# A front by halves of x, and contexts with the values as weights

### Which function is being tuned?

```python
x = x + xattn(layernorm(x), ctx, ctx, q_w, ..., o_b)
x = x + ffn(layernorm(x), gate_w, w_gate, ..., sw_down)
# xattn: each query p sees the keys p-64..p that exist
e = exp(scores - max); probs = e / sum(e)
ctx = einsum('bhqw,bhqwd->bhqd', probs, v_win)     # then @ o_w.T + o_b
# ffn
scores = softmax(x @ gate_w.T); topk_w, topk_i = top_k(scores, 2)
g = silu(x @ w_gate) * (x @ w_up); y = sum of combine * (g @ w_down) + shared
```

### What does the change do?

Front. The first weights' gate and up columns load by themselves on SyncE's queue, in the place of the values, which go to ScalarE's queue; the repeated far context (`ctx2T`) is no longer loaded but made by ScalarE. The first x group is turned, split and multiplied by halves of 256 columns. Tiles 0 to 2 are normalised by ScalarE, not VectorE, with GpSimd's reciprocal roots; turning them and the queries move behind `up(2)` and `gate(3)`.

Contexts. The values are the weights (a block of 32 columns for four heads, with zeros) and the turned probabilities stream; a second set of weights of ones gives the denominators for every feature. Each product writes one of four groups of 32 output rows. The context comes out turned already, so `turn_ctx` goes.

```diff
-AW, AW_W = columns(ctxT=NB * S_CTX, kw=D, kws=D, bias=6, gw=E, vw=D, ctx2T=NB * R2, qw=D, qws=D, ow=D)
+AW, AW_W = columns(ctxT=NB * S_CTX, kw=D, kws=D, bias=6, gw=E, vw=D, qw=D, qws=D, ow=D)
...
-        vpair = sb("vpair", [P, NB, H2, 2, DH + 1])
+        vblk = sb("vblk", [P, NB, H2, 2 * PAIR])
+        ones = sb("ones", [P, 2, 2 * PAIR])
...
-        W_LOADS = [(0, 1), (1, 3), (3, 6), (6, 10), (10, NCH)]
+        W_LOADS = [(0, 0, 2 * P), (1, 2 * P, 2 * CW), (2, 2 * CW, 4 * CW), (4, 4 * CW, 6 * CW), (6, 6 * CW, 10 * CW),
+                   (10, 10 * CW, NCH * CW)]
...
             sp.dma_start(c1_sb[:], c1).then_inc(ld_c1, 16)
-            sp.dma_start(attw_sb[:, AW_PARTS[1]:AW_PARTS[2]], attw[:, AW_PARTS[1]:AW_PARTS[2]]).then_inc(ld_values, 16)
+            sp.dma_start(w_cols[:, 0:2 * P], wall_cols[:, 0:2 * P]).then_inc(ld_w[0], 16)
...
             act.dma_start(attw_sb[:, AW_PARTS[0]:AW_PARTS[1]], attw[:, AW_PARTS[0]:AW_PARTS[1]]).then_inc(ld_keys, 16)
-            act.dma_start(w[:, 0:1, :], wall[:, 0:1, :]).then_inc(ld_w[0], 16)
+            act.dma_start(attw_sb[:, AW_PARTS[1]:AW_PARTS[2]], attw[:, AW_PARTS[1]:AW_PARTS[2]]).then_inc(ld_values, 16)
+            act.dma_start(w_cols[:, 2 * P:2 * CW], wall_cols[:, 2 * P:2 * CW]).then_inc(ld_w[1], 16)
...
+            def first_high(h):
+
+                pe.wait_ge(xT_hi_ready, h + 1)
+                for j, dst in enumerate((gate_ps, up_ps[0])):
+                    nc.tensor.matmul(dst[:, HALVES[h]], w_hi[:, 0, j * P:(j + 1) * P], xT_hi[:, 0, HALVES[h]],
+                                     start=True, stop=False, skip_group_check=True)
...
-                        turned = near[:, 4 * t + 2 * part + j // 2, 2 * (j % 2):2 * (j % 2) + 2, :].rearrange("q h k -> q (h k)")
+                        turned = near[:, 4 * t + j, 2 * part:2 * part + 2, :].rearrange("q h k -> q (h k)")
...
                 elif part < 2:
-                    for j in range(4):
-                        n = 4 * part + j
-                        last = nc.tensor.matmul(ctx_ps[t][:, 2 * n * (DH + 1):2 * (n + 1) * (DH + 1)],
-                                                probT[:, p % 2, j * P:(j + 1) * P], vpair[:, t, n].rearrange("r e d -> r (e d)"),
-                                                start=(n == 0), stop=False, skip_group_check=True)
+                    for at in (0, DC):
+                        for j in range(4):
+                            stationary = vblk[:, t, 2 * j + part, :] if at == 0 else ones[:, part, :]
+                            last = nc.tensor.matmul(dst[32 * j:32 * j + 32, at:at + P], stationary, probT[:, p % 2, j * P:(j + 1) * P],
+                                                    start=(part == 0 and at == 0), stop=False, skip_group_check=True)
...
-            def turn_ctx(t):
-                r = ATT_ROWS[t]
-                pe.wait_ge(cn_ready, t + 1)
-                nc.tensor.transpose(ctx_ps[t][:, TC:TC + r], cn[0:r, t, :], ident[0:r, 0:r]).then_inc(cT_ps, 1)
...
-            turn_x(0)
+            turn_x(0, 0, 2)
             project_far()
+            turn_x(0, 2, 4)
             pe.wait_ge(w_hi_ready, 1)
-            pe.wait_ge(xT_hi_ready, 1)
-            nc.tensor.matmul(gate_ps[:, :], w_hi[:, 0, 0:P], xT_hi[:, 0, :], start=True, stop=False)
-            nc.tensor.matmul(up_ps[0][:, :], w_hi[:, 0, P:2 * P], xT_hi[:, 0, :], start=True, stop=False)
+            first_high(0)
             pe.wait_ge(pool_gw, 1)
-            logits(0)
-            pe.wait_ge(xn1_ready, 1)
...
+            logits(0, 0, 2)
+            first_low(0)
+            first_high(1)
+            logits(0, 2, 4)
+            first_low(1)
```

More of the change, by code:

```diff
@@ L82 @@
 H2 = H // 2
+PAIR = 2 * DH
 R2 = H2 * NK2
@@ L128, in build @@
         sd = sb("sd", [P, NT + 4])
+        shift = sb("shift", [P, 3])
         xn = sb("xn", [P, NT + 3, D])
@@ L144, in build @@
         probT = sb("probT", [P, 2, 4 * P])
-        rden = sb("rden", [P, 3, H])
-        cn = sb("cn", [P, 3, D])
+        rden = sb("rden", [P, 3, P])
+        cv = sb("cv", [P, 3, P])
         cT = sb("cT", [P, 3, P])
@@ L190, in build, with split_cols @@
         ld_spread = [sem(f"ld_spread{i}") for i in range(len(PIECES) + 1)]
-        W_LOADS = [(0, 1), (1, 3), (3, 6), (6, 10), (10, NCH)]
+        W_LOADS = [(0, 0, 2 * P), (1, 2 * P, 2 * CW), (2, 2 * CW, 4 * CW), (4, 4 * CW, 6 * CW), (6, 6 * CW, 10 * CW),
+                   (10, 10 * CW, NCH * CW)]
+        w_cols, wall_cols = w[:].rearrange("p c n -> p (c n)"), wall.rearrange("p c n -> p (c n)")
+        w_split = [w_[:].rearrange("p c n -> p (c n)") for w_ in (w_hi, w_lo)]
+        def split_cols(c):
+            return slice(2 * P * min(c, 1) if c < 2 else c * CW, 2 * P if c == 0 else (c + 1) * CW)
         ld_w = [sem(f"ld_w{i}") for i in range(len(W_LOADS))]
@@ L234, in x_tile, with x_bank @@
             return xob[:, t + int(t >= OB), :]
+        def x_bank(g, cols):
+            return bank[3] if g == 0 and cols == HALVES[1] else att[0]
         def gate_bank(m):
-            if m in (1, 3):
-                return att[1]
-            if m == EXP_UNIT:
+            if m == 1:
+                return att[0]
+            if m in (2, EXP_UNIT):
                 return att[1]
@@ L350, in block_last_values @@
                 pool.wait_ge(v_ready, 1)
[L351 to L355, removed]
+                m8 = cc["m8"][0:R2, :, None]
+                nc.gpsimd.tensor_copy(ones2[:], m8.to_broadcast([R2, H2, DH]))
+                nc.gpsimd.tensor_tensor(vbd2[:].rearrange("r b j (h d) -> r (b j) h d", h=H2),
+                                        v2[:].rearrange("r b (j h d) -> r (b j) h d", j=2, h=H2),
+                                        m8[:, None, :, :].to_broadcast([R2, 2 * NB, H2, DH]), ALU.mult).then_inc(v2_ready, 1)
             def scale_hidden(m):
@@ L416, in weights_high, with xT_high @@
             def weights_high(c):
[L417 to L423, removed]
+                firsts = [load[0] for load in W_LOADS]
+                if c in firsts:
+                    act.wait_ge(ld_w[firsts.index(c)], 16)
+                nc.scalar.copy(w_split[0][:, split_cols(c)], w_cols[:, split_cols(c)]).then_inc(w_hi_ready, 1)
+            def xT_high(g, cols=slice(0, GT), n=3):
+                act.wait_ge(xT_ps, n)
+                nc.scalar.copy(xT_hi[:, g, cols], x_bank(g, cols)[:, cols]).then_inc(xT_hi_ready, 1)
             def xrT_copy():
@@ L434, in values @@
                     rows_ = slice(KEY2 * e, KEY2 * e + KEY2)
-                    pairs = value_ps[rows_, 0:NB * D].rearrange("k (n e d) -> k n e d", e=2, d=DH)
-                    last = nc.scalar.copy(vpair[rows_, :, :, e, 0:DH].rearrange("k b j d -> k (b j) d"), pairs[:, :, e, :])
+                    for a in range(2):
+                        cols = slice(PAIR * a + DH * e, PAIR * a + DH * e + DH)
+                        heads = value_ps[rows_, 0:NB * D].rearrange("k (n c) -> k n c", c=2 * PAIR)
+                        quads = vblk[rows_].rearrange("k b (j a) c -> k (b j) a c", a=2)
+                        last = nc.scalar.copy(quads[:, :, a, cols], heads[:, :, cols])
                 last.then_inc(v_ready, 1)
@@ L481, in scale_rows, with repeat_far_ctx, xn1_rows, xn1T_copy @@
                 for i, t in enumerate(tiles):
-                    act.wait_ge(xn_centred, n + i)
+                    act.wait_ge(xn_centred, n - 1 + i)
                     nc.scalar.activation(xn[:, t, :], xn[:, t, :], ACT.Copy, scale=rstd[:, t:t + 1]).then_inc(xn_scaled, 1)
+            def repeat_far_ctx():
+                act.wait_ge(ld_keys, 16)
+                last_ctx = aw["ctxT"].rearrange("p (b k) -> p b k", b=NB)[:, :, None, KEY2:S_CTX]
+                nc.scalar.copy(far_ctx[:].rearrange("p (b h k) -> p b h k", b=NB, h=H2),
+                               last_ctx.to_broadcast([P, NB, H2, NK2])).then_inc(far_ctx_ready, 1)
+            def xn1_rows():
+                act.wait_ge(shift_ready, 1)
+                for t in range(3):
+                    last = nc.scalar.activation(xn[:, NT + t, :], x_tile(t), ACT.Identity, bias=shift[:, t:t + 1],
+                                                scale=rstd[:, NT + t:NT + t + 1])
+                last.then_inc(xn1_ready, 1)
+            def xn1T_copy():
+                act.wait_ge(xn1T_ps, 1)
+                nc.scalar.copy(xn1T[:], down_ps[0][:, 0:NQ]).then_inc(xn1T_ready, 1)
             def deviation(a, b, n):
@@ L494, in _ @@
             deviation(5, 7, 2)
+            repeat_far_ctx()
             weights_high(0)
[L496 to L499, removed]
+            for h, cols in enumerate(HALVES):
+                xT_high(0, cols, h + 1)
             weights_high(1)
+            nc.scalar.activation(sd[:, NT + 1:NT + 2], sd[:, NT:NT + 1], ACT.Exp)
             weights_high(2)
             route_exp(0)
-            act.wait_ge(xn1T_ps, 1)
-            nc.scalar.copy(xn1T[:], down_ps[0][:, 0:NQ]).then_inc(xn1T_ready, 1)
-            weights_high(3)
```

(131 more changed lines are left out.)

78 lines of the change are left out of this document (30 added, 48 removed).

### Where does the old version spend its time?

How to read it: one execution, slowest core, us unless ns; L and a number is a source line. 1 busy time by engine, 2 the same in 40 slices (tenths; PEclk the granted TensorE clock), 3 DMA queues, 4 the chain that set the end, 5 groups by cost and what they waited for, 6 DMA issues and landing times.

```text
span 91.0 us, 1451 instructions
## 1 busy us (share of the span) xinstructions
PE 84.9 (93%) x435; PEld 63.5 (70%) x435; DVE 76.0 (84%) x163; ACT 56.5 (62%) x108; POOL 57.5 (63%) x55
## 2 busy tenths in 40 slices
PE   4977999999998999999999999899999999999960
PEld 1346667758665789888767788587787787887750
DVE  3395899999999998798779957898939869999990
ACT  0624998897486999426717376997244474468600
POOL 0206099678997899698949890000069999499500
PEclk9999999999999999999999999999999999999999
DMA  2989994039960000000000000002899300000003
GB/s 34 327 240 406 417 409 159 7 77 374 416 165 20 0 0 0 0 0 7 0 0 0 4 0 0 0 4 59 275 361 348 124 0 0 0 0 0 0 0 115
DMA packets 4055, 9.89 MB, mean 109 GB/s; under 512 B 576, under 2 KB 2368, under 8 KB 3792
## 3 DMA queue, kind: packets, MB, share of 16 engines
q1 hardware_dynamic: 3184, 8.75, 27.3%
q10 hardware_dynamic: 864, 1.05, 3.4%
HBM read 9.25 MB, written 0.56 MB: 108 GB/s over the span
## 4 chain that ended last, share of the span: by engine, by line
PE 75%; DVE 12%; DMA 6%; issue 2%; SPq 1%; ACT 1%; DVEq 0%
PE bank L906 12%; PE bank L865 10%; PE bank L867 9%; PE bank L866 9%; PE bank L913 6%; DMA attw_sb<-attw 6%; DVE hid_lo L728 3%; PE trio L865 2%; PE trio L867 2%; PE trio L866 2%; PE trio L1014 2%; PE bank L1014 2%; PE trio L986 2%; DVE raw L721 1%; DVE prob L675 1%
## 5 line engine op out<-in xcount | busy, mean ns | idle before, releaser
L366 POOL TENSOR_TENSOR hid<-raw,spread 128x512 f32<-128x512 f32 x22 | 34.3, 1576 | 15.1 <-DMA spread<-comb_rows 11.7
L728 DVE TENSOR_TENSOR hid_lo<-hid,hid_hi 128x512 fp32r<-128x512 f32 (+1 forms) x27 | 27.0, 1001 | 0.1
L334 POOL TENSOR_TENSOR w_lo<-w,w_hi 128x384 fp32r<-128x384 f32 x14 | 15.5, 1110 | 4.6 <-ACT w_hi L419 4.5
L464 ACT ACTIVATE sg<-bank 128x512 f32<-128x512 f32 (+1 forms) x18 | 10.7, 596 | 11.8 <-PE bank L867 11.8
L866 PE MATMUL bank<-xT_lo,w_hi 128*128 128x512 f32 (+1 forms) x44 | 17.4, 396 | 0.0
L721 DVE TENSOR_TENSOR raw<-sg,bank 128x512 f32<-128x512 f32 x22 | 15.0, 680 | 2.9 <-ACT sg L464 1.5
L865 PE MATMUL bank<-xT_hi,w_hi 128*128 128x512 f32 (+1 forms) x42 | 17.4, 413 | 0.0
L867 PE MATMUL bank<-xT_hi,w_lo 128*128 128x512 f32 (+1 forms) x44 | 17.4, 394 | 0.0
L471 ACT CAST hid_hi<-hid 128x512 fp32r<-128x512 f32 (+1 forms) x27 | 16.6, 616 | 0.9 <-POOL hid L366 0.6
L906 PE MATMUL bank<-hid_hi,w_hi 128*128 128x512 f32 (+1 forms) x26 | 10.7, 412 | 0.0
L913 PE MATMUL bank<-hid_lo,w_hi 128*128 128x512 f32 (+1 forms) x26 | 10.4, 402 | 0.0
(11 more groups left out here) (188 smaller groups left out, 142.7 us busy)
## 6 DMA issues: line engine op xcount, KB each, us to landing
spread<-comb_rows SPq DMA_DIRECT2D x2, 1024.0 KB, 8.5
w<-wall SPq DMA_DIRECT2D x2, 768.0 KB, 9.3
spread<-comb_rows SPq DMA_DIRECT2D x2, 768.0 KB, 5.5
spread<-comb_rows SPq DMA_DIRECT2D x4, 256.0 KB, 3.7
w<-wall SPq DMA_DIRECT2D x1, 576.0 KB, 7.9
xob<-x_tiles SPq DMA_DIRECT2D x2, 192.0 KB, 4.4
w<-wall SPq DMA_DIRECT2D x1, 384.0 KB, 6.9
outT<-xrT SPq DMA_DIRECT2D x3, 128.0 KB, 5.8
```

What stands on the lines that cost most here:

```text
L334: nc.gpsimd.tensor_tensor(w_lo[:, c, :], w[:, c, :], w_hi[:, c, :].bitcast(F32), ALU.subtract).then_inc(w_lo_ready, 1)
L366: nc.gpsimd.tensor_tensor(hid[:, m % 4, :], raw[:, m % RAW, :], spread[:, min(c - NSH, E), :], ALU.mult).then_inc(scaled, 1)
L464: nc.scalar.activation(sg[0:wc, m % 3, :], gate_bank(m)[0:wc, :], ACT.Silu).then_inc(silu_done, 1)
L728: nc.vector.tensor_tensor(hid_lo[0:wc, m % 4, :], hid[0:wc, m % 4, :], hid_hi[0:wc, m % 4, :].bitcast(F32), ALU.subtract).then_inc(lo_done, 1)
```

### How long did it take before?

| | us |
| --- | --- |
| median of 3 runs (lowest to highest) | 94.36 (92.86 to 94.69) |
| the profiled execution | 92.79 |
| its span | 91.0 |
| busy TensorE / VectorE / ScalarE / GpSimd | 84.9 / 76.0 / 56.5 / 57.5 |
| chain that ended last | TensorE 75%, VectorE 12%, DMA 6% |

### What happened to the run time?

Run time went up by 3.6%.

The changed kernel took 95.81 us (median of 4 runs, 95.51 to 96.30) against 93.61 us (4 runs, 92.52 to 94.69) for the kernel before on the same chip; the ratio is 1.0364, with a 95% interval of 1.0317 to 1.0411. Ratios are taken between undisturbed runs, which leaves the 94.36 and 94.69 us of the kernel before out of this one. It is slower by 3.6%.

The account below looks back on a forecast made before the run. The prediction took TensorE to set the pace from the first product on (75% of the chain). 94.36 less 1.0 (front) and 1.1 (contexts) gave about 92.2 us, range 90.0 to 94.3.

Parts of the forecast that it names:

- 1.0 us from the front: Before and around the first units: most of 1.11 us of TensorE idling and part of the copy's wait go.
- 1.1 us from the contexts: Middle: 1.2 us saved over four near contexts, about 0.5 for turned contexts, about 0.6 back for far parts and last tile.
- Only moved: Front: turning the first three tiles and the queries merely goes behind the first units; no cost was counted for it.
- early start: Front: values load 64 KB instead of 168 KB and x goes by halves, so most of 1.11 us idling before the first product goes.
- a smaller load of the values: Front: 64 KB instead of 168 KB, ahead of the weights on their queue, against a TensorE wait of 0.78 us.
- x turned by halves: Front: x turned, split and multiplied by halves, against TensorE's wait of 0.33 us for the turned x.
- the four output groups overlap: Near contexts on TensorE: sixteen passes in about 0.7 us each instead of 1.00 us, 1.2 us saved over four.
- The strongest way to the other side: Contexts: output groups run one after another, 1.0 us more for each of four, about 97 us; slower had chance 0.07.

### Why was the prediction wrong?

The forecast was 92.2 us, 1.0 us from the front and 1.1 us from the contexts; the kernel took 95.81 against 93.61 us.

**The main cause is the new front.** The old front with the new contexts takes 1.005 times the kernel before, so nearly all of the 3.6% is in the front: from the first product to the scores it needs 11.94 to 11.98 us at full clock, and 13.52 in the changed kernel's trace, in which the clock fell, instead of 9.76. With two steps moved, the ranking of the logits behind the first hidden product and the second group's routing weights one product sooner, the kernel takes 1.012 instead of 1.036 (1.022 and 1.020 with one of them alone, though the median with the ranking alone, 95.77 us, is no lower than the changed kernel's).

**"Only moved" was the step that failed.** The forecast counted 1.0 us for the front and took the turning of three tiles and the queries, which were placed behind later units, as work that costs the same wherever it stands. Before, they lay within and behind the first unit (1.5 us, from 10.63 to 11.20 and from 12.27 to 13.19), and filled TensorE while ScalarE, VectorE and GpSimd made what the next units need. Without them TensorE reaches the third unit too soon and stops twice: for GpSimd's split of its weights, from a last start at 11.17 to 12.04 us, and for VectorE's first hidden product, from 12.58 to 14.28. A pass there starts 0.23 us after the one before, so the two stops cost 0.64 and 1.47 us, 2.1 together, which is what the stage to the scores has grown by at full clock. The early start does not make the stops: TensorE idled 0.48 and 1.31 us with the first product at 7.40, and 0.41 and 1.30 with it at 9.24. VectorE, ScalarE and GpSimd were over 90% busy in the 1.3 us in which TensorE stood still. Some of that work was new to them: GpSimd's reciprocal roots, which the forecast did not price, end right ahead of the split that TensorE waits for, and VectorE's shifts (0.86 us) stand with the ranking ahead of the first hidden product. Taking the ranking out of the way cut the stage to 11.55 us only, since GpSimd and ScalarE were next. No run put the turning and the queries back, or the roots, so the share of each is read from the traces and not shown by a run.

**The 1.0 us of the early start was too much.** The forecast took it from two waits, for a smaller load of the values (0.78 us) and for x turned by halves (0.33 us). Halves hold: from the values' first product to the first unit's first product the six traces with the new front need 1.57 to 1.70 us, the two with the old one 2.01. The load does not: the values' product starts at 5.82 to 7.67 us in those six (mean 6.75), and at 6.97 and 6.42 in the two, and in the latest of the six TensorE still waits 1.37 us for the values. The 7.40 us of the first trace instead of 8.98 was in good part luck.

**A term was missing.** The second group's routing weights are turned one product later than before; the sum did not have that. They must go through memory and be broadcast before GpSimd can scale the first expert's unit, and that scaling came 0.9 us later after the logits (12.17 against 11.26 us with the old place put back). TensorE then waits 0.89 us for the unit's low half. From the logits to the last product the changed kernel needs 33.63 us, and 32.82 with the old place. The measured gain of putting it back, 1.036 to 1.020, is more than these 0.8 us; part of that may be the clock, which did not fall in that trace, and this stays open. The first group's weights are turned later as well. GpSimd waits 1.23 us for their broadcast instead of 0.35, which costs TensorE nothing in the changed kernel's trace; but in one trace, with only the ranking moved, that wait was 2.36 us and the stage behind the scores took 17.00 instead of 15.0 us.

**The contexts: right on TensorE, and a term left out.** The forecast let the four output groups overlap and took 1.1 us for the stage. The groups did overlap (sixteen passes in 0.58 us; 0.7 was assumed; the old eight passes took 0.8 to 0.9 in TensorE's timeline, and not the 1.00 that the forecast took from one row of the chain), and the stage from the probabilities to the first projection fell from 10.33 to 9.25 us, by 1.08. The Trainium skill, page "TensorEngine Tiling (Array Packing)", section Key Properties, states that different tiles of the array can load weights and multiply in parallel; the trace agrees, with 0.58 us for sixteen passes. What the sum left out is the denominators: for every feature, not for every head, they turn a reciprocal of 16 columns (0.24 us) into one of 128 (0.94 and 0.96 us), just ahead of the projections. TensorE stops 0.88 and 0.18 us there and 0.24 us for the rows behind them, and the stage to the second logits grows from 10.19 to 11.62 us. A multiply of the same shape takes 0.29 us. The Trainium skill, page "VectorE: DVE Perf Modes", section "First, the fixed hardware budget", says that a reciprocal is an iterated divide with a repeat count of 8; that it costs 3 times a multiply here agrees in direction. No run took the wide reciprocals back alone, so this cause is read from the trace. Net, the contexts cost 0.35 us, and alone they measure 1.005.

**The strongest way to the other side was the wrong one.** It had the output groups run one after another, 1.0 us more for each context. They did not.

**The clock: 1.5 us where it falls, but not the whole.** Where the granted clock fell behind the 1.3 us stop, the stage to the scores took 13.4 to 13.5 instead of 11.9 us; in the two traces compared that is 1.5 of the 2.7 us between the spans. But of the changed kernel's four runs, at clocks of 0.977 to 1.000, the one at full clock took 95.51 us, within 0.01 of the traced one at 0.980 and still 2.7 us above the traced run of the kernel before (92.79). With the stops filled by idle products the clock stayed up and the traced run took 94.48 us, but the median was 96.08. What costs as much in the runs at full clock no trace shows: a late first product (up to 9.24 us) or the late broadcast of the first group (2.0 us in one trace) would fit.

**What stays open.** The stages of the two traces add up to the 2.7 us between the spans: -1.58 +3.76 -0.45 -1.08 +1.43 +0.62. The first, the -1.58, is not what six traces give on average, and the second holds the 1.5 us of the clock, which not every run pays. The measured times lie further apart (3.6%) than the traced runs (2.9%), and with the ranking and the routing weights both moved 1.2% remain, of which the contexts alone make about 0.5%; the rest was not taken apart.

### What carries over to other kernels?

In a fixed program of a pacing engine, work that seems to stand in the way may be the filler that lets the other engines come up; before it is moved, read how busy they are in that stretch and when they can deliver what the next step needs. When an operand is widened to fit a faster product (here denominators for 128 features instead of 16 heads), follow it to the engine that reads it next and price it there. A step that feeds a long chain through memory (here the routing weights) has to be priced by when the chain ends, also if it moves by one product.

### What did the runs show of the hardware?

- The reciprocal on VectorE goes by its columns: 128x16 in 0.24 us, 128x64 in 0.55, 128x128 in 0.94 to 0.96, from PSUM in float32.
- The granted clock fell behind the same stop of TensorE in one run and not in another: after 1.31 us of idling it was 0.62 from 16 to 19 us in the changed kernel, after 1.30 us it stayed at 1.00 in the kernel whose second group's routing weights are turned one product sooner. With the new front and the old contexts it was 0.51 in that window. In the kernel before, runs at a mean clock of 0.981 or 0.982 took 93.85 to 94.70 us, and runs at 0.999 or 1.000 took 92.11 to 92.96.
- Small operations on VectorE can differ much in time: the shift of 128x3 elements took 0.78 to 0.86 us, where operations of 128x4 elements took 0.16 to 0.20, both with GpSimd busy beside them. Why was not tested.
